# Idle matmuls between the last attention group and the experts, and wider logit matmuls, in a one-layer language model tower

## The chip, the cores and the metric

The kernel runs on one core of one Trainium2 chip. The metric is the device time of one execution in microseconds (us); the median of several runs counts. TensorE is the matmul engine, VectorE (DVE) and ScalarE (ACT) do elementwise work, GpSimd (POOL) gathers and adds, SyncE (SP) issues the plain DMAs.

## What is computed

```python
h = tok(x)                                  # hashed 2-, 3-, 4-gram embeddings, projected to 128
h = h + attn(layernorm(h), Wq..Wo)          # 8 heads of 16, rotary, attention over the 16 sequences
h = h + ffn(layernorm(h), gate, experts)

# ffn: 8 experts, each of the 16 rows of 128 tokens
logits = einsum('bnd,de->bne', x, gate)
t = log(clip(logits, 1e-6))
for _ in range(8):                          # Sinkhorn
    t = t - logsumexp(t, axis=tokens)
    t = t - logsumexp(t, axis=experts)
vals, idx = top_k(exp(t) per expert, 16)    # 16 tokens per expert and row
out[idx] = (x[idx] @ experts[e]) * vals     # later experts overwrite earlier ones
```

## The kernel before, in words

The 2048 tokens pass through embedding, projection and attention in five groups (0 to 4; group 4 has 2 of the 16 tiles of 128 tokens). Each engine has one hand-written list of calls, run strictly in that order; semaphores tie the lists together. For each group the second layer norm gives `x2`, which is stored to a scratch tensor in DRAM by SP, and is also transposed by TensorE (`transpose_x2`, L781, matmul at L784) and copied into `x2T` as a high fp16 half (ACT, L481) and a low one (DVE, L1162).

`apply_h2` of group 4 on DVE (L1142, operation L1133) writes the same `x2` buffer that the store of group 3 still reads, so it waits for `x2_stored` of group 3. After it come, on one path:

1. TensorE transposes the two tiles of `x2` (L784), ACT copies them (L481).
2. The logits: 48 matmuls on TensorE, 32 from the high half (L912, L913) and 16 from the low half (L916), each with a 128x128 fp16 stationary operand out of `x2T` and the 8-column gate as the moving one.
3. DVE scales and clips them into `KA` (L1382). TensorE forms the first column sums (`column_sums`, L918: a short constant matmul L920 and an fp32 one L922, which shows as two instructions), and transposes `KA` (L927); ACT copies that to `KAT` (L608).
4. Sinkhorn in the linear domain: seven times, reciprocal on DVE (L1406), row sums on TensorE (L931, fp32, two instructions), reciprocal on DVE (L1409), column sums on TensorE (L920, L922). In between DVE fits in pieces of other work: the low halves of the experts (L1387) and of the gathered input `x2s` (L1394).
5. DVE makes `scaled` (L1416), TensorE multiplies it with `KAT` (L934), DVE takes reciprocals (L1418), the gates `G`, the top 16 with `max` and `match_replace` (L1419 to L1424), the mask (L1425) and the running count (L1428). TensorE counts later experts (L937), DVE makes `slot` and `wgate` (L1431, L1432), TensorE transposes both (L939, L941).
6. The experts, in four chunks of four rows: DVE builds one-hot matrices (L1439), TensorE gathers with them (L957) and transposes them (L965), DVE and ACT copy the gathered rows out (L1456, L619), TensorE applies the experts (`product`, L652 to L654, 24 matmuls of 64 columns a chunk), transposes (L985) and scatters (L997), and DVE or ACT adds the result (L1470, L643). SP stores four pieces of the output (L337).

TensorE's sequencer takes its list in order: a `wait_ge` holds up everything behind it.

Of the kernel before, what the change touches and what calls it, by code (L numbers as in the profile page):

```python
# [37 lines left out]
P = 128  # L38
T, S, D = 16, 128, 128
# [4 lines left out]
E = 8  # L44
# [16 lines left out]
W_V = W_PROJ + NG * D  # L61
# [3 lines left out]
W_GATE = W_K + D  # L65
W_BIAS = W_GATE + E
# [36 lines left out]
def lm_layer(nc, x_win, emb_2, emb_3, emb_4, weights, experts, bias_rows, consts, rope, pick, edge, out):  # L103
    with ExitStack() as ctx:
# [3 lines left out]
        def sem(name):  # L108
            return ctx.enter_context(nc.semaphore(name))

        def halves(name, shape):

            return [sb(name + "_hi", shape, F16), sb(name + "_lo", shape, F16)]
# [16 lines left out]
        w_h = halves("w", [P, W_BIAS - W_V])  # L130
# [28 lines left out]
        x2T = halves("x2T", [P, T, S])  # L159
# [3 lines left out]
        N_GROUPS = 5  # L163

        class Norm:
# [10 lines left out]
        ln_h, ln_h2 = Norm("ln_h"), Norm("ln_h2")  # L176
# [31 lines left out]
        bank = [ctx.enter_context(nc.psum_tensor(f"bank{n}", [P, 512], F32)) for n in range(8)]  # L208
# [37 lines left out]
        wo_done, h2_ready, x2_ready, x2T_done, x2T_hi, x2T_lo = (  # L246
            sem(n) for n in ("wo_done", "h2_ready", "x2_ready", "x2T_done", "x2T_hi", "x2T_lo"))
# [7 lines left out]
        scaled_ready, rowsumB_done, top_step, m_ready, later_done = (  # L255
            sem(n) for n in ("scaled_ready", "rowsumB_done", "top_step", "m_ready", "later_done"))
# [14 lines left out]
        Y_BANK = (4, 2)  # L271
        SCAT_BANK = (5, 0, 1, 5)
        ON_ACT = 1

        class Group:


            def __init__(self, k, first, n, pairs_before, h, xt, q, key, v, s, p, pv, at, wo, x2):
# [14 lines left out]
                  p=0, pv=(5,), at=2, wo=6, x2=4),  # L293
            Group(1, 2, 4, 1, h=6, xt=5, q=4, key=1, v=4, s=0,
                  p=0, pv=(1, 7), at=6, wo=4, x2=7),
            Group(2, 6, 4, 3, h=6, xt=5, q=1, key=3, v=0, s=3,
                  p=4, pv=(6, 7), at=7, wo=4, x2=2),
            Group(3, 10, 4, 5, h=7, xt=2, q=7, key=1, v=3, s=1,
                  p=1, pv=(0, 1), at=4, wo=3, x2=3),
            Group(4, 14, 2, 7, h=2, xt=0, q=5, key=6, v=1, s=3,  # L300
                  p=5, pv=(0,), at=1, wo=4, x2=4),
# [41 lines left out]
        def _(pool):  # L343
# [35 lines left out]
            pool.wait_ge(gated, 1)  # L379
            rows = slice(ON_ACT * CHUNK, (ON_ACT + 1) * CHUNK)  # L380
            pool.tensor_tensor(res[:, rows, :], res[:, rows, :], h2s[:, rows, :], ALU.add).then_inc(res_ready[ON_ACT], 1)  # L381


        @block.scalar
        def _(act):
# [227 lines left out]
            for step in range(NCH + 2):  # L613
# [18 lines left out]
                if 2 <= step:  # L632
                    c = step - 2
                    act.wait_ge(y_done, c + 1)
                    if c >= 2:
                        act.wait_ge(scat_done, c - 1)
                    act.activation(y[0][:, c % 2, :, :], bank[Y_BANK[c % 2]][:, :].rearrange("p (b d) -> p b d", b=CHUNK),
                                   ACT.Copy).then_inc(y_hi, 1)
            act.wait_ge(scat_done, ON_ACT + 1)
            act.wait_ge(gate_ready, 1)  # L640
            for b in range(CHUNK):
                row = ON_ACT * CHUNK + b
                ins = act.activation(res[:, row, :], bank[SCAT_BANK[ON_ACT]][:, b * D:(b + 1) * D], ACT.Copy,  # L643
                                     scale=gate_tok[:, row:row + 1])
# [4 lines left out]
        def _(pe):  # L649
            def product(dst, w, x, start=True, stop=True):  # L650

                pe.matmul(dst, w[0], x[0], start=start, stop=False)  # L652
                pe.matmul(dst, w[0], x[1], start=False, stop=False)  # L653
                return pe.matmul(dst, w[1], x[0], start=False, stop=stop)  # L654

            def bias(dst, n, tiles=TPS):

                pe.matmul(dst, mean_of[:, :], brow_h[:, n:n + 1, :].to_broadcast([P, tiles, D]),
                          start=True, stop=False)
# [19 lines left out]
            def project(g, i):  # L679
# [9 lines left out]
                                    start=False, stop=(i == g.n - 1 and n == NG - 1))  # L689
                ins.then_inc(proj_done, 1)  # L690

            def transpose_xn(g):
                pe.wait_ge(xn_ready, g.pairs_done)
                for i in range(g.n):
                    ins = pe.transpose(g.xt[:, i * D:(i + 1) * D], xn[:, i, :], ident)  # L695
                ins.then_inc(xnT_done, 1)
# [59 lines left out]
            def weigh_v(g, pair):  # L756
                pe.wait_ge(px_ready, (g.k + 1) * P_PAIRS)
                pe.wait_ge(v_lo, g.k + 1)
                for i in g.pairs[pair]:
                    for head in range(H):  # L760
                        at = ((i % 2) * H + head) * (HD + 1)
                        ins = product(g.pv[pair][:, at:at + HD + 1],
                                      [Px[:, part, i * H + head, :, :].rearrange("p s t -> p (s t)") for part in range(2)],
                                      [V1[part][:, i, head, :] for part in range(2)])
                ins.then_inc(pv_done, 1)

            def transpose_attn(g):
                pe.wait_ge(attn_ready, g.k + 1)
                for i in range(g.n):
                    ins = pe.transpose(g.at_bank[:, i * D:(i + 1) * D], attn[:, i, :], ident)  # L770
                ins.then_inc(attnT_done, 1)

            def project_out(g):
                pe.wait_ge(attnT_copied, g.k + 1)
                bias(g.wo, 2, g.n)
                for i in range(g.n):
                    ins = pe.matmul(g.wo[:, i * D:(i + 1) * D], attnT[:, i, :], w_sb[:, W_O:W_O + D],
                                    start=False, stop=(i == g.n - 1))
                ins.then_inc(wo_done, 1)

            def transpose_x2(g):  # L781
                pe.wait_ge(x2_ready, g.pairs_done)
                for i in range(g.n):
                    ins = pe.transpose(g.x2[:, i * D:(i + 1) * D], x2[:, i, :], ident)  # L784
                ins.then_inc(x2T_done, 1)
# [20 lines left out]
            rope(1, 3)  # L806
            pe.wait_ge(rope_lo, 5)
            transpose_xn(GROUPS[0])
            turn(3)
            query(GROUPS[0])  # L810
# [13 lines left out]
            project(GROUPS[2], 0)  # L824
            scores(GROUPS[0])
            transpose_xn(GROUPS[1])
            turn(7)
            query(GROUPS[1])
# [16 lines left out]
            transpose_prob(GROUPS[1])  # L845
            transpose_attn(GROUPS[0])
            transpose_xn(GROUPS[2])
            turn(11)
            project_out(GROUPS[0])
# [50 lines left out]
            transpose_prob(GROUPS[4])  # L900
            project_out(GROUPS[3])
            transpose_x2(GROUPS[2])
            weigh_v(GROUPS[4], 0)
            transpose_attn(GROUPS[4])
            project_out(GROUPS[4])
            transpose_x2(GROUPS[3])
            transpose_x2(GROUPS[4])

            gate = [w_h[n][:, W_GATE - W_V:W_BIAS - W_V] for n in range(2)]
            pe.wait_ge(x2T_hi, N_GROUPS)  # L910
            for b in range(T):
                pe.matmul(bank[0][:, b * E:(b + 1) * E], x2T[0][:, b, :], gate[0], start=(b == 0), stop=False)  # L912
                pe.matmul(bank[0][:, b * E:(b + 1) * E], x2T[0][:, b, :], gate[1], start=False, stop=False)  # L913
            pe.wait_ge(x2T_lo, N_GROUPS)
            for b in range(T):
                ins = pe.matmul(bank[0][:, b * E:(b + 1) * E], x2T[1][:, b, :], gate[0], start=False, stop=(b == T - 1))  # L916
            ins.then_inc(logits_done, 1)
            def column_sums(n):  # L918

                pe.matmul(bank[2][:, 0:T], ident_bf[:, :], off_row[:, :], start=True, stop=False)  # L920
                pe.wait_ge(r_ready, n + 1)
                pe.matmul(bank[2][:, 0:T], KA[:, :], R[:, :], start=False, stop=True).then_inc(colsum_done, 1)  # L922

            pe.wait_ge(off_ready, 1)
            pe.wait_ge(ka_ready, 1)
            column_sums(0)
            pe.transpose(bank[1][:, 0:P], KA[:, :], ident).then_inc(kaT_done, 1)  # L927
            pe.wait_ge(kaT_copied, 1)
            for n in range(SINKHORN_ITERS - 1):
                pe.wait_ge(c_ready, n + 1)  # L930
                pe.matmul(bank[3][:, 0:T], KAT[:, :], Cj[:, :], start=True, stop=True).then_inc(rowsum_done, 1)  # L931
                column_sums(n + 1)
            pe.wait_ge(scaled_ready, 1)
            pe.matmul(bank[3][:, 0:P], scaled[:, :], KAT[:, :], start=True, stop=True).then_inc(rowsumB_done, 1)  # L934
            pe.wait_ge(split_done, 1)
            pe.wait_ge(m_ready, 1)
            pe.matmul(bank[4][:, 0:P], later_bf[:, :], M_bf[:, :], start=True, stop=True).then_inc(later_done, 1)  # L937
            pe.wait_ge(slot_ready, 1)
            pe.transpose(bank[5][:, 0:P], slot[:, :], ident).then_inc(slotT_done, 1)  # L939
            pe.wait_ge(wg_ready, 1)  # L940
            pe.transpose(bank[6][:, 0:P], wgate[:, :], ident).then_inc(slotT_done, 1)  # L941

            pe.wait_ge(split_done, 1)
            pe.wait_ge(x2s_hi, 2)
# [68 lines left out]
        def _(dve):  # L1013
# [434 lines left out]
            for step in range(NCH + 3):  # L1448
# [9 lines left out]
                if 2 <= step <= NCH + 1:  # L1458
                    c = step - 2
                    low(y[1][:, c % 2, :, :], bank[Y_BANK[c % 2]][:, :].rearrange("p (b d) -> p b d", b=CHUNK),  # L1460
                        y[0][:, c % 2, :, :], y_hi, c + 1, y_lo)
                if 3 <= step and step - 3 != ON_ACT:
                    c = step - 3
# [90 lines left out]
```

## Time and profile before

| | |
|---|---|
| median of 3 runs | 156.58 us |
| lowest, highest | 156.36, 157.79 us |
| the profiled execution | 156.25 us |
| its span, first to last instruction | 154.4 us |
| mean granted TensorE clock | 0.81 of full speed |
| busy: TensorE matmul, weight load | 112.4 us (73%), 96.0 us (62%) |
| busy: DVE, ACT, POOL | 105.4 us (68%), 81.2 us (53%), 52.7 us (34%) |

The profiled execution takes 1.85 us more than its span (what lies before the first and after the last instruction). Rows of the chain of waits and of the timeline give the start and the length in us from the start of the span; "x4" merges four instructions of one line, and the start of the next row less this start, divided by the count, is the pitch at which they were issued. A matmul's length includes the time its result takes through the array, so lengths overlap. In the timeline of TensorE one instruction of an fp32 matmul is one of the two that a full fp32 product needs; a transpose of fp32 needs one.

### The profile page before, as it was taken

What the parts mean: (1) busy time and instruction counts of PE and PEld (TensorE: products, weight loads), DVE (VectorE), ACT (ScalarE), POOL (GpSimd) and SP (SyncE); (2) the same over time, 40 slices, a digit from 0 to 9 for tenths busy, and PEclk for the clock granted to TensorE, in tenths of its full rate; (3) what the DMA queues carried; (4) which work ended last, traced back from release to release, by engine and by line L of the source; (5) the groups of instructions that cost most, each with busy time, mean ns of one, the idle gap of its engine ahead of it and who ended that gap; (6) DMA issues with size and microseconds to landing.
All of it is one profiled execution on the core that took longest, in us unless ns stands there. A gap on an engine that the chain in (4) does not pass through costs nothing.

```text
span 154.4 us, 4573 instructions
## 1 busy us (share of the span) xinstructions
PE 112.4 (73%) x1870; PEld 96.0 (62%) x1870; DVE 105.4 (68%) x350; ACT 81.2 (53%) x160; POOL 52.7 (34%) x58
## 2 busy tenths in 40 slices
PE   0034995989898999989999997966276663279930
PEld 0012552988787989889999996954165552169920
DVE  2753125459759889979798899798634456874780
ACT  3103229368597389794998697674305000038840
POOL 4677777777778777770000000000000000000030
PEclk9999999599999699987999558697555555558995
DMA  3961112221222223121020004032359000000027
GB/s 97 254 199 47 49 51 53 55 53 51 55 55 53 55 51 89 38 48 37 6 63 9 4 0 140 4 103 75 94 210 316 25 0 0 0 0 4 0 68 204
DMA packets 9316, 10.49 MB, mean 68 GB/s; under 512 B 1424, under 2 KB 7824, under 8 KB 9040
## 3 DMA queue, kind: packets, MB, share of 16 engines
q1 hardware_dynamic: 7760, 7.11, 14.9%
q0 software_dynamic: 1536, 3.10, 7.8%
q8 instruction: 14, 0.23, 0.7%
q14 instruction: 6, 0.05, 0.1%
HBM read 7.11 MB, written 3.15 MB: 66 GB/s over the span
## 4 chain that ended last, share of the span: by engine, by line
PE 46%; DVE 22%; ACT 17%; issue 8%; DMA 3%; DVEq 0%; SPq 0%; ACTq 0%
ACT Qx L440 6%; PE bank L687 6%; PE bank L652 5%; PE bank L653 4%; PE bank L654 4%; ACT Px L469 4%; PE bank L922 3%; PE bank L931 3%; PE bank L709 3%; PE bank L676 2%; DMA x_scratch<-x 2%; PE bank L957 2%; ACT embT L389 2%; PE bank L695 2%; PE bank L753 2%
## 5 line engine op out<-in xcount | busy, mean ns | idle before, releaser
L349 POOL DMA_INDIRECT emb<-emb,idx_all x48 | 48.9, 1018 | 17.1 <-issue 13.7
L381 POOL TENSOR_TENSOR res<-res,h2s 128x512 f32<-128x512 f32 x1 | 1.3, 1263 | 79.5 <-ACT res L643 79.5
L687 PE MATMUL bank<-w_sb,embT 128*128 128x128 f32 x96 | 16.7, 319 | 0.8 <-DVE embT L1151 0.5
L687 PEld LDWEIGHTS bank<-w_sb,embT 128*128 128x128 f32 x96 | 14.9, 228 | 2.5 <-issue 0.8
L440 ACT ACTIVATE Qx<-QT,c_sb 128x512 f16<-128x512 f16 (+1 forms) x16 | 13.9, 928 | 0.5 <-DVE QT L1162 0.5
L389 ACT ACTIVATE embT<-bank 128x384 f32<-128x384 f32 x13 | 6.4, 491 | 13.7 <-PE bank L676 13.7
L469 ACT ACTIVATE Px<-PT,of_slot 128x1024 f16<-128x1024 f16 (+1 forms) x14 | 12.8, 972 | 0.0
L652 PE MATMUL bank<-KT_hi,Qx 128*128 128x16 f16 x128 | 10.3, 171 | 2.0 <-ACT Qx L440 1.9
L619 ACT ACTIVATE xg<-bank 128x512 f16<-128x512 f32 x4 | 2.4, 598 | 17.9 <-PE bank L957 17.9
L652 PEld LDWEIGHTS bank<-KT_hi,Qx 128*128 128x128 f16 x128 | 10.0, 98 | 2.6 <-issue 2.3
L652 PE MATMUL bank<-V_hi,Px 128*128 128x17 f16 x128 | 10.4, 172 | 0.7 <-DVE Px L1204 0.7
L676 PE MATMUL bank<-c_sb,emb 128*128 128x128 f32 x48 | 10.4, 336 | 0.6 <-DMA emb<-emb,idx_all 0.6
L652 PEld LDWEIGHTS bank<-V_hi,Px 128*128 128x128 f16 x128 | 10.0, 97 | 1.0 <-DVE Px L1204 1.0
L654 PE MATMUL bank<-V_hi,Px 128*128 128x17 f16 x128 | 10.3, 171 | 0.0
L653 PE MATMUL bank<-V_lo,Px 128*128 128x17 f16 x128 | 10.3, 171 | 0.0
L654 PE MATMUL bank<-KT_hi,Qx 128*128 128x16 f16 x128 | 10.3, 171 | 0.0
L653 PE MATMUL bank<-KT_lo,Qx 128*128 128x16 f16 x128 | 10.3, 171 | 0.0
L653 PEld LDWEIGHTS bank<-V_lo,Px 128*128 128x128 f16 x128 | 10.0, 97 | 0.1
L654 PEld LDWEIGHTS bank<-KT_hi,Qx 128*128 128x128 f16 x128 | 10.0, 98 | 0.0
L653 PEld LDWEIGHTS bank<-KT_lo,Qx 128*128 128x128 f16 x128 | 9.9, 98 | 0.0
L654 PEld LDWEIGHTS bank<-V_hi,Px 128*128 128x128 f16 x128 | 9.9, 97 | 0.0
L1175 DVE TENSOR_SCALAR Qx<-QT,c_sb 128x1024 f16<-128x1024 f16 (+1 forms) x24 | 9.6, 449 | 0.0
(192 smaller groups left out, 354.8 us busy)
## 6 DMA issues: line engine op xcount, KB each, us to landing
x2s<-x_scratch SPq DMA_DIRECT2D x1, 1024.0 KB, 5.1
h2s<-h_scratch SPq DMA_DIRECT2D x1, 1024.0 KB, 8.0
out<-res SPq DMA_DIRECT2D x4, 256.0 KB, 2.6
emb<-emb,idx_all POOLq DMA_INDIRECT x48, 2.6
h_scratch<-h SPq DMA_DIRECT2D x3, 256.0 KB
x_scratch<-x SPq DMA_DIRECT2D x3, 256.0 KB, 3.1
exp_sb<-experts SPq DMA_DIRECT2D x1, 512.0 KB, 6.1
w_sb<-weights SPq DMA_DIRECT2D x1, 454.0 KB, 3.3
```

What stands on the lines that cost most here:

```text
L349: pool.indirect_dma_start(emb[:, j % 8, n, :], None, tables[n], bass.IndirectOffsetOnAxis(ap=idx_all[:, j, n:n + 1], axis=0), bounds_check ...
L389: act.activation(embT[:, j % TPS, :], bank[EMB_BANK[j]][:, 0:NG * D], ACT.Copy, scale=UP).then_inc(embT_copied[j % TPS], 1)
L440: ins = act.activation(Qx[:, :, 0:g.w, head, :], QT[:, :, 0:g.w, :], ACT.Copy, scale=group[:, head:head + 1])
L469: ins = act.activation(Px[:, :, g.at, slot_in, :], PT[:, :, g.at, :], ACT.Copy, scale=of_slot[:, slot_in:slot_in + 1])
L652: pe.matmul(dst, w[0], x[0], start=start, stop=False)
L653: pe.matmul(dst, w[0], x[1], start=False, stop=False)
L654: return pe.matmul(dst, w[1], x[0], start=False, stop=stop)
L676: ins = pe.transpose(bank[EMB_BANK[j]][:, n * D:(n + 1) * D], emb[:, j % 8, n, :], ident)
L687: ins = pe.matmul(g.h[:, i * D:(i + 1) * D], embT[:, j % TPS, n * D:(n + 1) * D], w_sb[:, W_PROJ + n * D:W_PROJ + (n + 1) * D], start=Fals ...
L709: pe.matmul(dst[:, t * g.w:(t + 1) * g.w], w[part][:, t, :], xnT[0][:, 0:g.n, t, :], start=False, stop=False)
L922: pe.matmul(bank[2][:, 0:T], KA[:, :], R[:, :], start=False, stop=True).then_inc(colsum_done, 1)
L1175: ins = dve.tensor_scalar(Qx[:, :, 0:g.w, head, :], QT[:, :, 0:g.w, :], group[:, head:head + 1], None, ALU.mult)
```

## The change

`idle(times, spare)` is a new helper on TensorE: that many matmuls of a 128x128 fp16 stationary operand with 128 fp16 columns, both the same slice of the weights, written into a bank that nobody reads (6, once 7). It is called at 17 places of the list between `transpose_x2` of group 2 and the experts, 223 matmuls in all: 90 around group 4's attention and layer norm, its transposes and `KA`, 84 in the Sinkhorn loop and right behind it (13 blocks of 6 in the loop and one after it), and 49 in the top-k stage. New waits stand between some of them (`h2_ready`, `var_ready`, `shift_ready` of group 4; steps 3 to 8 of the top-k chain, `top_step`), each followed by further idle matmuls. The logits read the 8-column gate operand four times over through a broadcast, so each matmul has 32 columns and writes four copies of its 8 results, 128 columns apart; only the first copy is read.

```diff
+        TOP_RECIPROCAL = 3
...
+            def idle(times, spare=6):
+
+                for _ in range(times):
+                    pe.matmul(bank[spare][:, 0:P], w_h[0][:, 0:P], w_h[0][:, 0:P], start=True, stop=True)
...
             transpose_x2(GROUPS[2])
+            idle(6)
             weigh_v(GROUPS[4], 0)
+            idle(16)
             transpose_attn(GROUPS[4])
+            idle(4)
             project_out(GROUPS[4])
             transpose_x2(GROUPS[3])
+            idle(8)
+            pe.wait_ge(h2_ready, N_GROUPS)
+            idle(8)
+            pe.wait_ge(ln_h2.var_ready, N_GROUPS)
+            idle(14)
+            pe.wait_ge(ln_h2.shift_ready, N_GROUPS)
+            idle(10)
             transpose_x2(GROUPS[4])
-
-            gate = [w_h[n][:, W_GATE - W_V:W_BIAS - W_V] for n in range(2)]
+            idle(9)
+
+            gate = [w_h[n][:, W_GATE - W_V:W_BIAS - W_V].unsqueeze(1).to_broadcast([P, 4, E]) for n in range(2)]
+            logits = bank[0][:, :].rearrange("p (r c) -> p r c", r=4)
             pe.wait_ge(x2T_hi, N_GROUPS)
             for b in range(T):
-                pe.matmul(bank[0][:, b * E:(b + 1) * E], x2T[0][:, b, :], gate[0], start=(b == 0), stop=False)
-                pe.matmul(bank[0][:, b * E:(b + 1) * E], x2T[0][:, b, :], gate[1], start=False, stop=False)
+                pe.matmul(logits[:, :, b * E:(b + 1) * E], x2T[0][:, b, :], gate[0], start=(b == 0), stop=False)
+                pe.matmul(logits[:, :, b * E:(b + 1) * E], x2T[0][:, b, :], gate[1], start=False, stop=False)
...
             def column_sums(n):
 
                 pe.matmul(bank[2][:, 0:T], ident_bf[:, :], off_row[:, :], start=True, stop=False)
+                if n >= 1:
+                    idle(6)
                 pe.wait_ge(r_ready, n + 1)
                 pe.matmul(bank[2][:, 0:T], KA[:, :], R[:, :], start=False, stop=True).then_inc(colsum_done, 1)
 
             pe.wait_ge(off_ready, 1)
+            idle(8)
             pe.wait_ge(ka_ready, 1)
             column_sums(0)
             pe.transpose(bank[1][:, 0:P], KA[:, :], ident).then_inc(kaT_done, 1)
+            idle(7)
             pe.wait_ge(kaT_copied, 1)
             for n in range(SINKHORN_ITERS - 1):
+                if n >= 1:
+                    idle(6)
                 pe.wait_ge(c_ready, n + 1)
                 pe.matmul(bank[3][:, 0:T], KAT[:, :], Cj[:, :], start=True, stop=True).then_inc(rowsum_done, 1)
                 column_sums(n + 1)
+            idle(6)
             pe.wait_ge(scaled_ready, 1)
             pe.matmul(bank[3][:, 0:P], scaled[:, :], KAT[:, :], start=True, stop=True).then_inc(rowsumB_done, 1)
+            idle(10)
+            for n in range(TOP_RECIPROCAL, TOP_RECIPROCAL + 6):
+                pe.wait_ge(top_step, n)
+                idle(4)
             pe.wait_ge(split_done, 1)
             pe.wait_ge(m_ready, 1)
             pe.matmul(bank[4][:, 0:P], later_bf[:, :], M_bf[:, :], start=True, stop=True).then_inc(later_done, 1)
+            idle(6)
             pe.wait_ge(slot_ready, 1)
             pe.transpose(bank[5][:, 0:P], slot[:, :], ident).then_inc(slotT_done, 1)
             pe.wait_ge(wg_ready, 1)
             pe.transpose(bank[6][:, 0:P], wgate[:, :], ident).then_inc(slotT_done, 1)
+            idle(9, 7)
```

## Rows read from the trace of the kernel before

**Rows 1.** The page's granted TensorE clock in 40 equal slices, tenths of full speed.

```profile
PEclk9999999599999699987999558697555555558995
```

**Rows 2.** Busy time by stretch: us, then busy (instructions) per engine, PEclk, DMA share, GB/s.

```profile
85.50:92.00 6.50, 6.50 (x114) 6.00 (x113) 5.67 (x15) 5.23 (x10) 0.00 (x0) 0.50 0.00 0
92.30:95.50 3.20, 2.28 (x91) 2.18 (x87) 3.13 (x12) 3.20 (x7) 0.00 (x0) 1.00 0.31 88
102.50:105.70 3.20, 1.60 (x48) 1.26 (x45) 2.99 (x16) 1.45 (x6) 0.00 (x0) 1.00 0.33 101
105.90:139.90 34.00, 19.08 (x148) 15.47 (x148) 21.01 (x69) 6.35 (x13) 0.00 (x0) 0.50 0.23 78
140.10:150.10 10.00, 7.80 (x148) 6.93 (x144) 6.95 (x18) 7.33 (x16) 1.26 (x1) 1.00 0.10 28
```

**Rows 3.** The chain that ended last, from 96 us on: start, us, what.

```profile
106.64 3.27 DMA x_scratch<-x
...
110.04 0.61 DVE x L1133 x2
...
110.69 0.70 PE bank L784 x2
...
113.34 0.30 DVE KA L1382
...
114.39 0.31 PE bank L927
...
115.05 0.62 PE bank L931 x2
115.69 0.27 DVE R L1409
...
127.53 0.62 PE bank L922 x2
...
128.94 0.81 PE bank L934 x2
...
134.00 0.49 PE bank L939
```

**Rows 4.** Timeline of TensorE: start, us, engine, line, operation, out and in, shapes.

```profile
104.81 0.44 PE L770 MATMUL bank<-c_sb,attn 128*128 128x128 f32 x2 [1.15 <-DVE attn L1218]
...
111.91 0.17 PE L913 MATMUL bank<-w_lo,x2T_hi 128*128 128x8 f16 x1
...
112.73 0.57 PE L916 MATMUL bank<-w_hi,x2T_lo 128*128 128x8 f16 x16
...
138.36 0.63 PE L965 MATMUL bank<-ident_h,onehot 128*128 128x128 f16 x4
138.79 0.26 PE L652 MATMUL bank<-xg,exp_hi 128*128 128x64 f16 x1
...
140.04 0.39 PE L957 MATMUL bank<-onehot,x2s_hi 128*128 128x128 f16 x4
140.26 0.39 PE L957 MATMUL bank<-onehot,x2s_lo 128*128 128x128 f16 x4
...
140.98 0.19 PE L652 MATMUL bank<-xg,exp_hi 128*128 128x64 f16 x1
...
141.67 0.64 PE L985 MATMUL bank<-c_sb,yT 128*128 128x128 f32 x4
```

**Rows 5.** One line's instructions, L985: ns min/median/max of one, first and last start.

```profile
L985 PE MATMUL bank<-c_sb,yT x16: 272/273/309, 141.7 to 146.5; 128*128 128x128 f32 x16
```

**Rows 6.** Timeline of ACT and DVE: start, us, operation, and in brackets the idle time before.

```profile
117.64 2.00 ACT L612 ACTIVATE x2s_hi<-x2s 128x1024 f16<-128x1024 f32 x2 [2.64 <-DMA x2s<-x_scratch]
...
127.39 0.36 DVE L1394 TENSOR_TENSOR x2s_lo<-x2s,x2s_hi 128x256 f16<-128x256 f32 x1
...
135.64 0.68 DVE L1439 TENSOR_TENSOR onehot<-slotT,slot_no 128x512 f16<-128x512 f16 x1
136.72 0.69 DVE L1456 CAST xg<-bank 128x512 f16<-128x512 f32 x1 [0.39 <-PE bank L957]
```

More of the change, by code:

```diff
@@ L902, in _ @@
             transpose_x2(GROUPS[2])
+            idle(6)
             weigh_v(GROUPS[4], 0)
+            idle(16)
             transpose_attn(GROUPS[4])
+            idle(4)
             project_out(GROUPS[4])
             transpose_x2(GROUPS[3])
+            idle(8)
[5 more added lines that the diff above has]
+            idle(10)
             transpose_x2(GROUPS[4])
-            gate = [w_h[n][:, W_GATE - W_V:W_BIAS - W_V] for n in range(2)]
+            idle(9)
+            gate = [w_h[n][:, W_GATE - W_V:W_BIAS - W_V].unsqueeze(1).to_broadcast([P, 4, E]) for n in range(2)]
+            logits = bank[0][:, :].rearrange("p (r c) -> p r c", r=4)
             pe.wait_ge(x2T_hi, N_GROUPS)
             for b in range(T):
-                pe.matmul(bank[0][:, b * E:(b + 1) * E], x2T[0][:, b, :], gate[0], start=(b == 0), stop=False)
-                pe.matmul(bank[0][:, b * E:(b + 1) * E], x2T[0][:, b, :], gate[1], start=False, stop=False)
+                pe.matmul(logits[:, :, b * E:(b + 1) * E], x2T[0][:, b, :], gate[0], start=(b == 0), stop=False)
+                pe.matmul(logits[:, :, b * E:(b + 1) * E], x2T[0][:, b, :], gate[1], start=False, stop=False)
             pe.wait_ge(x2T_lo, N_GROUPS)
             for b in range(T):
-                ins = pe.matmul(bank[0][:, b * E:(b + 1) * E], x2T[1][:, b, :], gate[0], start=False, stop=(b == T - 1))
+                ins = pe.matmul(logits[:, :, b * E:(b + 1) * E], x2T[1][:, b, :], gate[0], start=False, stop=(b == T - 1))
             ins.then_inc(logits_done, 1)
```

## The prediction

> **What bounds the kernel now.** I read the page's clock row first. From about 106 to 140 us TensorE is granted half its full rate, 1.2 of 2.4 GHz, nearly without a break [rows 1]; the busy times by stretch give 0.50 for 105.9 to 139.9 us and 1.00 for 140.1 to 150.1 us [rows 2]. So the question is what the end of the kernel pays for the lower level. The chain of waits answers it [rows 3]. Up to 110.04 us it doesn't go through TensorE: DVE's `apply_h2` of group 4 waits for the store of group 3's `x2`, a DMA of 3.27 us issued at 106.64. From there on TensorE and DVE (with ACT at two places) alternate and never overlap: x2 transposed (110.69), `KA` (113.34), row sums of the first iteration (115.05), and so on to the column sums at 127.53, then the top-k (128.94) and the slots (134.00). Every ns off a TensorE step of this chain is a ns off the end, as long as nothing else is late.
>
> **What TensorE did before the clock moved.** In 92.3 to 95.5 us it ran matmuls with few columns at 1.00, with a third of the time idle, and the next stretches show 0.50 again; in 102.5 to 105.7 it was busy 1.60 of 3.20 us in 48 instructions, and fell; in 105.9 to 139.9 it ran 148 instructions in 34 us and stayed low [rows 2]. In 140.1 to 150.1 us the same number, mostly of 64 and 128 columns, kept 1.00 [rows 2, 4]. I conclude that what keeps the full rate is dense streaming of wide matmuls, and that short ones don't do it even when the engine has no gap: 85.5 to 92.0 us is busy 6.50 of 6.50 us at 0.50 [rows 2]. The change puts matmuls of 128 columns into every gap from 101 us on and makes the logits four times as wide. I therefore expect 1.00 from before 105.9 us to the experts. The rule of the Trainium skill here (TensorE: Matmul & The Clock Gate, section Why this matters for your kernels) ties a fall to idle gaps between bursts. Its advice would be met here already by the Sinkhorn loop, whose gaps are short, and by the busy stretch at 85.5; the trace shows both at 0.50, so this case does not agree, and by that rule alone the fillers would buy nothing in the loop.
>
> **Prices at the two levels.** An fp32 pair on 128 columns takes 0.44 us at 1.00 (104.81) and 0.69 to 0.70 at 0.50 (110.69) [rows 3, 4]: 0.25 less. A single fp32 transpose takes 0.27 at 1.00 [rows 5] and 0.49 in the chain at 134.00, including about 0.02 of hand-over [rows 3]: 0.20 less. Four fp16 matmuls of 128 columns: 138.36 to 138.79 is 0.43 us at 0.50, 0.107 each; 140.04 to 140.26 is 0.22 at 1.00, 0.055 each [rows 4]. The chunk of 24 expert matmuls of 64 columns: 138.79 to 140.04 is 1.25 us, against 0.69 (140.98 to 141.67) at 1.00 [rows 4]: 0.56 less. An fp32 pair with 16 moving columns, the Sinkhorn step, never occurs at 1.00 here. It is 0.62 us at 0.50 [rows 3] and consists almost only of the same two fp32 weight loads; bounds are 0.20 less (one single transpose's gain) and 0.25 (the pair of 128 columns). I take 0.22, nearer the lower end as fewer columns stream.
>
> **The change, part by part, if the clock holds.**
>
> *Up to 110.64 us: nothing.* The store's DMA sets 110.04 [rows 3]. Fillers there go into gaps (attention of group 4: 1.15 us idle before 104.81 [rows 4], in front of which 16 fillers take 16 x 0.055 = 0.88 us). The added waits for `h2_ready`, `var_ready` and `shift_ready` have only fillers and `transpose_x2` of group 4 behind them, which needs `x2`, later than all three. The last block of 10 ends 0.55 us after `shift_ready`, which precedes `x2` by DVE's 0.61 us apply alone, without the wait before it. Project-out of group 4 gets faster by some 0.3 us, which the DMA hides.
>
> *x2 transposes: -0.25.*
>
> *Logits, 48 matmuls: 0.* With 8 columns they are issued 0.82 us / 31 = 26.5 ns apart (111.91 to 112.73); with 64 columns at 1.00 it is 0.69 / 24 = 29 ns [rows 4]. 32 columns should stay at the same floor; bounds -0.05 and 48 x 2.5 ns = +0.12. The 8 fillers behind them take 0.44 us, and `KA` needs its drain of 0.17, a hand-over and 0.30 us on DVE [rows 3, 4], 0.5 in all: they just fit.
>
> *First column sums and transpose of KA: -0.22 and -0.20 = -0.42.* The 7 fillers, 0.39 us, lie beside ACT's copy and its two hand-overs, 115.05 less the transpose's end at 114.70 = 0.35 us [rows 3], plus 0.16 of the transpose's own latency; again a close fit.
>
> *Sinkhorn: 14 steps x -0.22 = -3.08.* From 115.05 to 127.53 thirteen steps take 12.48 us, 0.96 each: 0.62 TensorE, 0.27 DVE, the rest hand-over [rows 3]. A new step is 0.74. TensorE issues its own pair in 0.62 - 0.17 = 0.45 us now and 0.23 then (0.17 is the drain [rows 4]), the constant matmul takes 0.03 and six fillers 6 x 0.055 = 0.33: 0.59 of 0.74, so 0.15 us of slack. The page named above (section Back-to-back issue gap) gives about 81 ns for a pair of weight load and matmul at 128 columns; an estimate by that is 0.49 us for a block, 0.01 over the room, some 0.1 to 0.2 us in the sum; the rows show 55 ns, and I go by them. DVE's side work (0.36 us at 127.39, started 0.18 us after the reciprocal [rows 6]) ends at 0.54, also inside 0.74. The piece that needs `x2s_hi` comes in the fourth iteration, now at about 118.7, when ACT's first cast (117.64 plus half of 2.00 [rows 6]) is just done; it is later than DVE's reciprocal there by at most 0.1 us and covered by the 0.2 us left.
>
> *`scaled` product: -0.28* (pair on 128 columns that also streams fp32 columns; bounds 0.25 and 0.40). *Top-k: 0*, all DVE; each block of 4 takes 0.22 us beside steps of 0.3 us and more. *Slot transpose: -0.20.*
>
> *Experts: -1.4.* First gather, 8 matmuls x 0.052 = -0.42, of which DVE's second one-hot (135.64 plus 0.68 against a copy at 136.72 [rows 6]) permits 0.40; second gather -0.42; then the transposes (4 x 0.052) and the 24 expert matmuls (-0.56) would make it -1.6, but the third gather must wait for DVE's copy of the second one, 0.69 us, which leaves -1.4. From 140.04 on the clock was 1.00 before, so nothing more.
>
> Sum: 0.25 + 0.42 + 3.08 + 0.28 + 0.20 + 1.4 = 5.63, say 5.6 us. The profiled execution would go from a span of 154.4 (156.25 with what lies around it) to 148.8 (150.65). Its time lies 0.3 below the median, so the forecast is 156.58 - 5.6 = **151.0 us**. By the bounds: Sinkhorn 2.8 to 3.5, scaled 0.25 to 0.40, logits +0.12 to -0.05, experts 1.2 to 1.6: 5.0 to 6.2 us, that is 150.4 to 151.6; with the spread of the runs before (0.2 below to 1.2 above their median) 150.2 to 152.4.
>
> **Rivals.**
>
> *A. The clock holds through the logits and falls inside the loop* (chance 0.12). The loop is the thinnest place: 768 filler columns per 0.74 us. At 0.50 six fillers take 6 x 0.107 = 0.64 us, with the pair's 0.45 and the constant's 0.03 it is 1.12 a step, thinner still, so it would not come back there. Each such step costs 1.12 - 0.74 = 0.38 us against the forecast. A fall half-way is 7 x 0.38 = 2.7: 153.7 us. For it: the same program at the earlier stages changes level every few us [rows 1]. Against: nowhere before are 128-column matmuls this dense at 0.50 without the level rising right after (138.36 on, then 1.00 at 140.1 [rows 2, 4]).
>
> *B. The clock doesn't hold before the loop, or fillers don't move it* (0.08). Then the fillers are in the way: 14 steps less the first, 13 x 0.16 = 2.1; the block before `KA` 8 x 0.107 = 0.86 against 0.5, +0.3; the one before `KAT` +0.2; the last top-k block 0.43 us against the mask's step, +0.1. Nothing is gained: 156.6 + 2.7 = 159.3 us, slower. It decides at 0.48 us of room (0.96 - 0.45 - 0.03), or 80 ns per filler.
>
> *C. The clock holds but another wait takes some of it* (0.08): the input cast behind the x2s DMA, a close filler block, or wide logits costing more. Two such of 0.5 to 1 us: 152.5.
>
> The forecast itself has 0.72. Faster by over 1% (about what a measurement of this kernel can tell from no change): forecast, C and nearly all of A, 0.88; within 1%: late A or early B, 0.04; slower: 0.08. The range: 150.0 to 153.8 takes in the bounds, C and the half-way case of A.
>
> **What would show it.** Right: granted clock 1.00 through 105.9 to the experts; steps of 0.74 us in the loop, pairs of about 0.40; DVE's reciprocals waiting for TensorE and never TensorE's pair behind a filler; `x2` of group 4 still at 110; first gather to third gather 3.0 us instead of 4.4. Wrong: any stretch at 0.50 in the loop with steps over 1 us (A, B); idle time of DVE in the loop ended by ACT's cast (C); logits pitched over 29 ns; a start of `x2` of group 4 that moved, which would mean that the DMA is not the bound before 110 us.

## The result

| | kernel before | changed kernel |
|---|---|---|
| median (lowest to highest), 4 executions each | 156.47 us (156.31 to 157.79) | 151.09 us (150.59 to 154.05) |
| span of the profiled execution | 154.4 us | 149.2 us |
| mean granted TensorE clock | 0.81 | 0.961 |

The ratio is 0.964, with a 95% interval of 0.958 to 0.969: 5.4 us at the medians, 5.2 us between the two spans. The forecast was 151.0 us. One of the four executions took 154.05 us, at a mean clock of 0.933 against 0.950 to 0.961 in the other three; it counts in the median, and the ratio, like every ratio below, leaves out executions over 1.5% above the fastest of their kernel.

The page's clock row of the changed kernel, to set against [rows 1]:

```profile
PEclk9999999999999999997799999559999999999998
```

Busy time by stretch, columns as in [rows 2]:

```profile
93.40:99.90 6.50, 5.58 (x100) 5.29 (x97) 5.27 (x24) 3.68 (x9) 0.00 (x0) 0.50 0.27 78
100.20:147.70 47.50, 37.36 (x580) 31.07 (x578) 33.50 (x109) 17.52 (x38) 1.26 (x1) 1.00 0.26 86
```

The stretch that was granted 0.50 for 34 us [rows 2] is gone: 1.00 from 100.2 to 147.7 us. Next the chain that ended last, to set against [rows 3]:

```profile
106.62 3.78 DMA x_scratch<-x
...
110.53 0.61 DVE x L1164 x2
...
111.19 0.44 PE bank L790 x2
...
114.81 0.37 PE bank L955 x2
115.20 0.35 PE bank L696 x6
115.55 0.38 PE bank L942 x2
...
116.28 0.40 PE bank L955 x2
...
124.50 0.39 PE bank L942 x2
...
125.67 0.50 PE bank L959 x2
...
130.40 0.34 PE bank L969
```

Read from milestone to milestone, starts against starts of [rows 3, 4], the gain adds up (the third gather starts at 134.90 in the timeline shown below, 140.04 before):

| from, to | before | after | difference | forecast |
|---|---|---|---|---|
| start of span, x2 transposes of group 4 | 110.69 | 111.19 | +0.50 | 0 |
| to the first row sums | 4.36 | 3.62 | -0.74 | -0.67 |
| to the last column sums (13 steps) | 12.48 | 9.69 | -2.79 | -2.86 |
| to the scaled product | 1.41 | 1.17 | -0.24 | -0.22 |
| to the slot transpose | 5.06 | 4.73 | -0.33 | -0.28 |
| to the third gather | 6.04 | 4.50 | -1.54 | -1.60 |
| to the end | 14.36 | 14.30 | -0.06 | 0 |

One thing in this chain misleads. "PE bank L696 x6", the idle matmuls, stands between the pairs as if they held the next one up. The timeline of the same kernel, TensorE and DVE, shows otherwise:

```profile
115.03 0.17 PE L938 MATMUL bank<-off_row,ident_bf 128*128 128x16 bf16 x1
115.06 0.49 PE L696 MATMUL bank<-w_hi 128*128 128x128 f16 x6
115.22 0.26 DVE L1440 RECIPROCAL R<-bank 128x16 f32<-128x16 f32 x1 [0.38 <-PE bank L955]
...
115.53 0.39 PE L942 MATMUL bank<-R,KA 128*128 128x16 f32 x2
...
134.90 0.38 PE L988 MATMUL bank<-onehot,x2s_hi 128*128 128x128 f16 x4
```

The reciprocal ends at 115.48 and the pair that needs it starts 0.05 us later, as without fillers. The six were issued from 115.06 on at 0.055 us each, so the last at 115.34; only their drain lasts to 115.55. They overlap the wait, they don't set it.

### The profile page after: what moved, and what is told of

The parts are those of the page before. It is cut to its first block, busy times and chain, and to the rows that moved or that the text cites. A ratio compares the mean times of both kernels' runs of the same rounds, so it can differ in the third digit from the quotient of the medians.

```text
span 149.2 us, 5018 instructions
## 1 busy us (share of the span) xinstructions
PE 118.6 (79%) x2093; PEld 100.6 (67%) x2093; DVE 105.4 (71%) x350; ACT 81.2 (54%) x160; POOL 52.7 (35%) x58
## 4 chain that ended last, share of the span: by engine, by line
PE 41%; DVE 23%; ACT 19%; issue 9%; DMA 4%; DVEq 0%; SPq 0%; ACTq 0%
ACT Qx L441 6%; PE bank L688 6%; PE bank L653 5%; ACT Px L470 4%; PE bank L696 4%; PE bank L655 4%; PE bank L654 4%; DMA x_scratch<-x 3%; PE bank L677 2%; PE bank L942 2%; PE bank L955 2%; ACT embT L390 2%; PE bank L715 2%; PE bank L701 2%; DMA edge_sb<-edge 1%
## 5 line engine op out<-in xcount | busy, mean ns | idle before, releaser
L696 PE MATMUL bank<-w_hi 128*128 128x128 f16 x223 | 17.4, 219 | 0.9 <-DVE rinv L1449 0.5
L696 PEld LDWEIGHTS bank<-w_hi 128*128 128x128 f16 x223 | 13.9, 100 | 2.0 <-DVE rinv L1449 0.7
L653 PEld LDWEIGHTS bank<-KT_hi,Qx 128*128 128x128 f16 x128 | 9.9, 97 | 2.2 <-issue 1.9
```

The lines of the kernel that those rows point to most:

```text
L696: pe.matmul(bank[spare][:, 0:P], w_h[0][:, 0:P], w_h[0][:, 0:P], start=True, stop=True)
```

## The experiments

A ratio is to executions of the kernel before in the same series, so to the same chip; the three series had medians of 157.66, 158.21 and 157.69 us for it, higher and wider than in the comparison above (one execution in the second took 183.37 us), and absolute times of different series should not be set side by side.

### Are wide matmuls needed, or only instructions?

```diff
-                    pe.matmul(bank[spare][:, 0:P], w_h[0][:, 0:P], w_h[0][:, 0:P], start=True, stop=True)
+                    pe.matmul(bank[spare][:, 0:16], w_h[0][:, 0:P], w_h[0][:, 0:16], start=True, stop=True)
```

> The changed kernel with idle matmuls of 16 columns for 128; as many instructions, weight loads and waits. Theory (streamed columns count): 0.50 from about 106 to 140 us as before the change, and since a block of six takes only 6 x 0.026 = 0.16 us nothing is late: 156.5 us, loop steps 0.96 us. Rival (having TensorE issue something without gaps is enough, whatever its width): clock 1.00, 151.1 us.

158.28 us, ratio 1.001 (0.994 to 1.008): nothing of the gain is left. By stretch:

```profile
101.50:108.00 6.50, 4.53 (x94) 4.04 (x92) 6.12 (x26) 4.34 (x11) 0.00 (x0) 1.00 0.28 82
108.30:142.20 33.90, 24.36 (x343) 21.16 (x342) 19.89 (x66) 5.82 (x11) 0.00 (x0) 0.50 0.23 79
```

343 instructions and 24.36 us of busy time in 33.9 us, and still 0.50. Issuing the same number of instructions does not bring the full level; making them wide does. This is the cleanest of the runs: instructions, waits and weight loads are those of the change. One thing it doesn't separate: a block of six thin matmuls also fills only about 0.16 us of a step where six wide ones fill 0.33. Whether the columns of one instruction or the time that a block fills matters would need twelve thin ones a block, which was not run.

### Are the fillers in the loop needed?

Without the 13 blocks in it (the same two lines go in `column_sums` and in the loop around it, as in the next two edits):

```diff
-                if n >= 1:
-                    idle(6)
```

> The changed kernel without the 13 blocks of 6 in the Sinkhorn loop; everything else kept. Theory: the clock falls within the first steps of the loop, steps go back to 0.96 us, so up to 14 x 0.22 = 3.1 us are given back, less what is left at the start; the blocks in the top-k stage raise it again before the experts: 153.5 to 154.2 us. If the level stays low through the experts another 1.4 to 2 us: 155.6 to 156.2. Rival (holding up to the loop is enough): steps 0.74 us and 151.1 us.

155.23 us, ratio 0.985 (0.973 to 0.997). The chain, TensorE's pairs in the loop:

```profile
117.21 0.41 PE bank L940 x2
117.96 0.41 PE bank L951 x2
118.70 0.62 PE bank L940 x2
119.66 0.62 PE bank L951 x2
120.62 0.62 PE bank L940 x2
```

Steps of 0.75 us while the level lasts, of 0.96 once it has fallen (118.7 us here), pairs of 0.41 and of 0.62: the loop's term of the sum, seen within one execution. TensorE's gaps in the loop were only 0.33 to 0.35 us long, and it fell all the same. The level returned at 132.4 us, before the experts, as expected.

With half of them:

```diff
                 if n >= 1:
-                    idle(6)
+                    idle(3)
```

> The change with 3 idle matmuls for 6 in each block of the loop. Theory (density matters): too thin, the clock falls in the loop's first steps, steps of 0.96 us from there, up again in the top-k stage: like the run without any, 2.2 to 3.1 us slower than the change. Rival (short gaps are what matters): holds, the same time as the change.

154.45 us, ratio 0.978 (0.964 to 0.993); the change itself had 153.72 us in this series, so the 2.2 to 3.1 us expected don't show in the medians. By stretch:

```profile
101.30:121.40 20.10, 16.09 (x255) 13.37 (x254) 13.95 (x54) 7.91 (x18) 0.00 (x0) 1.00 0.46 159
121.70:131.70 10.00, 9.66 (x67) 7.57 (x66) 6.32 (x24) 0.00 (x0) 0.00 (x0) 0.50 0.00 1
```

Three a block are too few: at 121.5 us, in the loop, it fell. TensorE was busy 9.66 of 10.00 us at 0.50 behind that, so a high busy share on the page doesn't mean the full clock. The time itself separates the three kernels badly; the trace does it.

### How many are too many?

```diff
                 if n >= 1:
-                    idle(6)
+                    idle(12)
```

> The change with 12 idle matmuls for 6 in each of the 13 blocks of the loop. Theory: the clock holds, but a block takes 12 x 0.055 = 0.66 us and with the pair's 0.23 and the constant's 0.03 a step is 0.90 to 0.92 us for 0.74: 13 x 0.17 = 2.2 us more, about 153.3 us at the speed of the first chip. Rival (the fillers yield to the real pair, by the order in which weights are loaded ahead): no change against six.

153.45 us; in the trace 1.00 from 99.8 to 147.5 us. The loop's pairs in the chain:

```profile
115.98 0.18 PE bank L942 x2
116.85 0.18 PE bank L955 x2
117.73 0.18 PE bank L942 x2
```

A step is 0.87 us instead of 0.745: the fillers are now in the way, as the theory says, at 13 x 0.13 = 1.7 us rather than 2.2. Of the 0.87, 12 x 0.055 = 0.66 is the block, which leaves 0.21 for the pair and the constant matmul; I had put 0.23 and 0.03. The rival (no cost) is out. Beside the change itself, run in the same series:

> The change as it is, once more, beside the runs below on one chip. Every theory: ratio to the kernel before 0.964, granted clock 1.00 from before 106 us to the experts, loop steps 0.74 us. If the loop is the thin place, one execution in several falls there and takes 2 to 3 us more.

153.72 us (151.93, 153.03, 154.40, 159.82), ratio 0.977 (0.964 to 0.990). Its trace is that of the best execution and has 1.00 through the loop with steps of 0.745. The mean clock of each execution tells part of what the other three lacked: 0.949 in the best one, 0.890 in that of 154.40 us and 0.702 in that of 159.82 us, so those two lost the full level for longer. But 153.03 us came with 0.948: that 1.1 us is not the clock's. So twelve a block cost 1.7 us in the trace and nothing in the median, which the spread of the change can cover; it doesn't prove that twelve hold the clock more often.

### Is it lost for good, once lost, and what does the cold case cost?

The 75 idle matmuls ahead of the logits and the three waits between them taken out, everything from the logits on kept:

```diff
             transpose_x2(GROUPS[2])
-            idle(6)
             weigh_v(GROUPS[4], 0)
-            idle(16)
             transpose_attn(GROUPS[4])
-            idle(4)
             project_out(GROUPS[4])
             transpose_x2(GROUPS[3])
-            idle(8)
-            pe.wait_ge(h2_ready, N_GROUPS)
...
-            idle(10)
             transpose_x2(GROUPS[4])
-            idle(9)
```

> The changed kernel without the 75 idle matmuls ahead of the logits (and without the three waits between them); wide logits and all from there on kept. Theory: the clock falls to 0.50 at about 106 us as before the change; in the loop at 0.50 a step with its block takes 0.45 + 0.03 + 0.64 = 1.12 us for 0.96 and it does not come back: 158.5 to 159.3 us, slower than the kernel before. Rival (the wide logits and the blocks at the loop's start bring it back): 1.00 for most of the loop, 151.5 to 153 us.

155.31 us, ratio 0.984 (0.973 to 0.995), so not slower than the kernel before as expected. The four executions are of two kinds: 156.03 and 156.46 us at a mean clock of 0.869, 153.78 and 154.59 at 0.912. The trace is of the one of 156.03 us, 1.0% below the median of before; it alone is known to have run the loop low. By stretch, and behind it the loop in the timeline of TensorE:

```profile
107.10:134.10 27.00, 23.30 (x226) 21.81 (x226) 14.72 (x55) 3.65 (x7) 0.00 (x0) 0.50 0.29 99
134.40:151.20 16.80, 11.65 (x211) 10.21 (x208) 12.20 (x29) 9.41 (x20) 1.26 (x1) 1.00 0.10 29
```

```profile
117.98 0.80 PE L696 MATMUL bank<-w_hi 128*128 128x128 f16 x6
118.57 0.55 PE L931 MATMUL bank<-R,KA 128*128 128x16 f32 x2
118.97 0.80 PE L696 MATMUL bank<-w_hi 128*128 128x128 f16 x6
119.56 0.55 PE L944 MATMUL bank<-Cj,KAT 128*128 128x16 f32 x2
```

Half of the theory is right: it fell at 107.0 us and stayed at 0.50 through the loop, wide logits and blocks of six notwithstanding. Its price is wrong. Six fillers took 0.59 us, not 0.64, the pair's own issue 0.40, not 0.45, and the constant matmul comes in every other step only: 1.00 us a step for my 1.12, only 0.04 over the 0.96 of before. The weight loads (PEld), in this run and then in the kernel before, give the likely reason for the pair:

```profile
118.47 0.55 PEld L931 LDWEIGHTS bank<-R,KA 128*128 128x128 f32 x2
```

```profile
116.00 0.50 PEld L922 LDWEIGHTS bank<-R,KA 128*128 128x128 f32 x2 [0.43 <-DVE R L1409]
```

Behind the block the first load starts 0.10 us ahead of the pair's matmul (118.57), while fillers are still being issued; in the kernel before, which waits, 0.01 us ahead of it (116.01). And the blocks of the top-k stage brought the level back at 134.2 us, in front of the experts, which the kernel before had only at 139.9: first to third gather takes 2.96 us, as in the change, so the experts' 1.4 us are kept.

### Are the wide logits needed?

```diff
-            gate = [w_h[n][:, W_GATE - W_V:W_BIAS - W_V].unsqueeze(1).to_broadcast([P, 4, E]) for n in range(2)]
+            gate = [w_h[n][:, W_GATE - W_V:W_BIAS - W_V] for n in range(2)]
...
-                pe.matmul(logits[:, :, b * E:(b + 1) * E], x2T[0][:, b, :], gate[0], start=(b == 0), stop=False)
+                pe.matmul(bank[0][:, b * E:(b + 1) * E], x2T[0][:, b, :], gate[0], start=(b == 0), stop=False)
```

(and the other two matmuls of the logits likewise)

> The changed kernel with the logits back at 8 columns a matmul, all idle matmuls kept. Theory (wide dense matmuls hold the clock, and once lost inside the loop it stays lost): the logits are 48 short matmuls in 1.3 us, so the level may fall to 0.50 right behind them; then every loop step is about 1.1 us and the time 157 to 159 us. Rival (the wide logits are decoration, the fillers around them are enough): clock 1.00 through the loop, steps of 0.74 us, 151.1 us.

Both answers in one kernel. Ten executions: 150.89 and 152.13 us, and eight from 155.27 to 157.76; median 156.46 against 157.66 for the kernel before. The first of them has the trace, with 1.00 all along:

```profile
100.20:144.20 44.00, 37.55 (x580) 31.17 (x579) 33.00 (x107) 17.71 (x39) 0.99 (x1) 1.00 0.23 79
```

So 8 columns can go well, but mostly don't. The eight ran at mean clocks of 0.854 to 0.889, the two good ones at 0.950 and 0.930, so the eight did lose the full level; the traced execution above, low from 107 to 134 us, had 0.869. That they lost it right behind the logits is argued only, since none of them has a trace. Widening costs nothing: at 1.00, logits of 32 columns in the changed kernel and of 8 in this one both follow each other at 25.2 ns.

### Are the fillers of the top-k stage needed?

```diff
-            idle(10)
-            for n in range(TOP_RECIPROCAL, TOP_RECIPROCAL + 6):
-                pe.wait_ge(top_step, n)
-                idle(4)
...
-            idle(6)
...
-            idle(9, 7)
```

> The change without the 49 idle matmuls in and behind the top-k stage (and without the waits on its steps). Theory: TensorE rests for 3 us there, the clock falls to 0.50 in or behind it, and the experts' first 3 us run at 0.50: 1.4 to 1.8 us slower than the change, the loop as fast as with it. Rival (the level is not lost over 3 us with one product in them): the same time as the change.

153.70 us, ratio 0.970 (0.960 to 0.981). By stretch, then the gathers in the chain:

```profile
101.30:128.30 27.00, 23.10 (x337) 18.92 (x335) 19.27 (x72) 8.33 (x19) 0.00 (x0) 1.00 0.34 118
128.60:138.50 9.90, 5.96 (x61) 5.27 (x62) 7.02 (x19) 2.77 (x5) 0.00 (x0) 0.50 0.01 2
```

```profile
133.04 1.03 PE bank L982 x8
134.09 0.70 DVE xg L1481
134.93 1.01 PE bank L982 x8
```

The loop kept 1.00, then TensorE had 3.2 us without work ahead of the later-experts product (127.1 to 130.3 us), and the level fell at 128.5, within them. The first two gathers are 1.89 us apart, as before the change (1.89 there too, by 135.67 and 137.56 of its chain), against 1.48 with it. The level came back at 138.7, 5.7 us behind the first gather. The median, against the change's ratios of 0.964 and 0.977 in other series, does not settle the 1.4 to 1.8 us; the trace shows the mechanism.

### The DMA that sets 110 us

In the changed kernel DVE waited 1.23 us for group 3's store, 0.54 in the kernel before. A buffer of its own for group 4's two tiles takes that wait away without taking a semaphore that is needed (the store of group 3 still reads the old buffer):

```diff
+        x2_last = sb("x2_last", [P, 2, D])
+
+        def x2_of(g):
+            return x2_last if g.k == 4 else x2
+
...
-                wait_freed(dve, x2T_done, g.k)
-                wait_freed(dve, x2_stored, g.k * 16)
-                apply(ln_h2, g, pair, h2, 0, x2).then_inc(x2_ready, 1)
+                if g.k < 4:
+                    wait_freed(dve, x2T_done, g.k)
+                    wait_freed(dve, x2_stored, g.k * 16)
+                apply(ln_h2, g, pair, h2, 0, x2_of(g)).then_inc(x2_ready, 1)
```

> The change, and group 4's normalised tiles in a buffer of their own, so that they don't wait for the store of group 3. Theory (the path before 110 us goes through that DMA): x2 of group 4 starts when its shift is ready, at about 109.3 instead of 110.5 us, and the end moves 0.9 to 1.2 us. Rival: the input x2s, which is loaded when the stores are done, still lands at about 117.7 us; the first piece of it that DVE needs in the loop is then 0.7 to 1 us late and takes the gain back: 0 to 0.3 us.

150.68 us (149.76 to 151.56), ratio 0.956 (0.946 to 0.965), beside 0.977 for the change alone in the same series. DVE's timeline with the buffer:

```profile
110.81 0.16 DVE L1140 SCALAR_TENSOR_TENSOR ln_h_shift_by<-ln_h_moments,ln_h_rstd 128x2 f32<-128x2 f32 x1
111.00 0.60 DVE L1169 TENSOR_SCALAR x_last<-h,ln_h_rstd,ln_h_shift_by 128x128 f32<-128x128 f32 x2
...
118.68 0.26 DVE L1446 RECIPROCAL R<-bank 128x16 f32<-128x16 f32 x1 [0.49 <-PE bank L960]
119.42 0.26 DVE L1443 RECIPROCAL Cj<-bank 128x16 f32<-128x16 f32 x1 [0.49 <-PE bank L947]
119.60 0.36 DVE L1431 TENSOR_TENSOR x2s_lo<-x2s,x2s_hi 128x256 f16<-128x256 f32 x1
```

The tiles follow their shift by 0.03 us, and the first piece of `x2s` delays nothing: the reciprocals around it stay 0.745 us apart. So the wait is gone and the rival is out. The size expected, 0.9 to 1.2 us, agrees with the traces (waits of 1.23 us in the changed kernel and 1.48 in its repetition against none here, and 38.7 us from `x2` to the end in all three); the 3.0 us between the two medians is more than that and mostly the spread of the change. The same edit in the kernel before:

> The kernel before the change with only the buffer of its own for group 4. Theory (before 110 us the store's DMA sets the pace, and the change did nothing there): x2 of group 4 starts right after its shift, 0.5 us earlier in the profile of before, up to 1.2 us where the store takes 4 us: 0.3 to 0.8% faster. Rival (the DMA's wait only covers other lateness): no difference.

156.74 us, ratio 0.996 (0.991 to 1.001): the sign and size expected (0.3 to 0.8%), but not clear of nothing. It fits that the wait is smaller there.

With the buffer and 8 fillers a block for 6, and beside it the buffer alone once more:

> The change with group 4's normalised tiles in a buffer of their own and 8 idle matmuls for 6 in each block of the loop. Theory (six fill a step to 0.59 of 0.74 us, so two more fit, and a denser loop loses the clock more seldom): steps of 0.74 to 0.76 us, the best time of the buffer alone or up to 0.3 us more, and a smaller spread between executions. Rival (eight are already in the way): steps over 0.78 us, 0.5 us and more above the buffer alone.

> The change with the buffer of its own for group 4, once more, as the yardstick for the run before it. Theory: 4.5 to 5% below the kernel before; no execution with x2 of group 4 waiting for a store.

Buffer and eight: 150.27 us (149.75 to 151.34, six executions), ratio 0.959 (0.953 to 0.964), the smallest spread in the three series. Buffer alone: 151.37 us (148.72 to 152.35, six executions), 4.0% below that series' median of before and not the 4.5 to 5% expected; in its trace `x2` of group 4 follows its shift by 0.04 us. The best time with eight is 1.0 us above the best of the buffer alone where at most 0.3 was expected, the median 1.1 us below. The reciprocals with eight:

```profile
114.58 0.26 DVE L1443 RECIPROCAL Cj<-bank 128x16 f32<-128x16 f32 x1 [0.21 <-PE bank L947]
115.32 0.26 DVE L1446 RECIPROCAL R<-bank 128x16 f32<-128x16 f32 x1 [0.21 <-PE bank L960]
116.07 0.26 DVE L1443 RECIPROCAL Cj<-bank 128x16 f32<-128x16 f32 x1 [0.21 <-PE bank L947]
```

Still 0.745 us: eight fit, twelve don't. In its own series this version's median is 7.4 us below that of before. Against the change it can be compared only across series.

## Why the prediction was right, point by point

**The number.** 151.0 for 151.09 us is closer than the forecast deserves. The profiled execution was forecast at 150.65 us and took 151.14, and the same kernel in a later series gave a ratio of 0.977, not 0.964. The upper bound of the sum was also added wrong: its terms give 6.4 us, not 6.2.

**The clock holds.** Right, and by the mechanism given: thin fillers, the same in number, bring nothing (ratio 1.001), wide ones bring 3.6% (2.3% in the later series). One of the readings behind it was too strong, though. The stretch from 85.5 to 92.0 us, which I took for short matmuls without a gap, also holds wide ones:

```profile
86.94 1.12 PE L753 MATMUL bank<-c_sb,prob 128*128 128x128 f32 x4
...
89.34 1.92 PE L777 MATMUL bank<-w_sb,attnT 128*128 128x128 f32 x8
```

and the level rose right at its end (1.00 from 92.3 us [rows 2]). It doesn't show that short matmuls alone stay low; the thin fillers show it better.

**The loop, 14 x 0.22.** 13 steps gave 2.79 us and the last one 0.24. The fp32 pair with 16 columns, which never ran at 1.00 before, takes 0.41 in the run without fillers in the loop, against 0.62. The bound from two weight loads was the right way to size it. The slack of 0.15 us is confirmed from both sides: eight fit, twelve cost 0.13 a step.

**Logits 0, x2 transposes, KA.** 0.74 against 0.67; the surplus is that the logits are issued 25.2 ns apart at 1.00, for 26.5 at 0.50. The close filler blocks held nothing up: the row sums start at 114.79 in the timeline, 0.05 after ACT's copy.

**Scaled product, slots, experts.** 0.33 and 1.54 against 0.28 and 1.60. The slot transpose was mis-sized: I took 0.27 us from a transpose in a row of others, and alone it took 0.34 in the chain for 0.49 before, 0.15 saved for 0.20. The gathers came out as worked out, with DVE's copy as the new limit (first to third gather 2.96 us, from 131.94 to 134.90; forecast 3.0).

**Nothing before 110 us.** The step that failed. I said that the DMA sets 110.04, and that a moved start would mean that it doesn't. It does set it, but it isn't constant. It took 3.27 us before and 3.78 after, and `x2` of group 4 moved from 110.04 to 110.53. That is the +0.50 that turned 5.6 into 5.2. In the other traces the same store took 3.27 to 4.17 us. Project-out of group 4 is faster, so the next store is issued 0.56 us behind it rather than 0.74. That isn't the reason: the gap was 0.56 us in the run without early fillers and 0.55 in that with thin ones, and the store took 3.27 and 4.11 us. What lengthens it is open.

**The rivals.** B (the clock isn't held, slower than before, 159.3 us) is refuted as a price: the traced execution without early fillers, low from 107 to 134 us, took 156.03 us, 1.0% less than the median of before. What I had wrong is the cost of a block, 0.16 a step where 0.04 was measured: I added up the pair and the block although the pair is issued 0.05 us faster behind a block than after a wait, and the block itself is 0.05 us shorter. And I had not counted that the top-k blocks raise the clock by themselves. A (it falls inside the loop) is real: three fillers a block do just that, at 0.22 a step; with six, by the 1.00 us measured, it would be 0.26 and not 0.38. Its chance of 0.12 looks low, as one of the first four executions (154.05 us, mean clock 0.933) and two of four later ones (0.890 and 0.702) lost the level for longer than the rest; where they lost it is not shown. The Trainium skill (TensorE: Matmul & The Clock Gate, section Why this matters for your kernels) asks for no long idle gaps. The top-k run agrees: 3.2 us without work, and it fell within them. The run without fillers in the loop and the thin fillers show that the advice isn't enough: gaps of 0.35 us and less, and 0.50.

## What to carry to other kernels

Where a chain of small matmuls and elementwise steps runs at the low TensorE clock, wide idle matmuls in the gaps can pay even though nobody reads what they compute; size a block so that it ends before the operand of the next real matmul is ready, and leave no stage between out. Judge it by the granted clock in the trace and by the times and mean clocks of many executions, not by TensorE's busy share or by one time. When the waits on one engine shrink, look at the next fixed thing on the path (here a buffer shared with a store) and take it off in the same go.

## What was not expected of the hardware

Executions place the changes of the clock differently even in stages where no edit was made: the kernel before was granted 0.50 from 27.4 us and from 51.3 us on for some us each, the changed one 1.00 up to 69.3 us. The later stages shift as well: the last `x2` tiles of group 3 were ready between 106.3 and 108.3 us in the traces here. It limits what a single profile can tell of 1 us. A pair of fp32 matmuls with 16 columns behind queued fillers took 0.40 us to issue at 0.50, less than the 0.45 of one that TensorE waits for.
